# Second attention as a rolling pipeline over batches, with a full-row fill product per head

### Which function is being tuned?

```python
x = x + attn_a(norm(x))      # 16 heads of 16 rows each
x = x + ffn(norm(x))         # MLP and 2048 experts by product keys
x = x + attn_b(norm(x))      # 32 batches, 16 heads of 256 rows, head size 8
x = x + ffn(norm(x))

def attn_b(x):
    qkv = einsum('bse,fe->bsf', x, W_qkv) + b_qkv
    q, k, v = split(qkv.reshape(b, 16, 256, 24), 3, axis=-1)
    w = softmax(einsum('bhqd,bhkd->bhqk', q, k) / sqrt(8))
    context = einsum('bhqk,bhkd->bhqd', w, v).transpose(0, 2, 1, 3).reshape(b, 256, 128)
    return einsum('bse,fe->bsf', context, W_out) + b_out
```

### What does the change do?

- All engines run steps of one shape from k = -2 to 32, unrolled by four in the loop. Head s of batch k's scores goes with the maxima of the head six further on: of batch k + 1 for s < 10, of batch k + 2 for s of 10 and above.
- The turns of q, k and of q with its maxima go between heads (s of 0, 2 and 11), as do the last values products (1, 3), the turns of the context (5, 6, 8), the projection (10), and the copies on DVE and ACT.
- `rows`, `q_x`, `k_xt` get four buffers instead of two, `q_xt` and `q_xt2` two instead of one; the turned q with maxima goes through `ps_g` instead of `ps_pv`.
- Before each head's scores PE multiplies `ident16` (128x128) with 512 columns of `k_xt`, all 128 rows, into the same `ps_w` bank; the scores that follow overwrite it. These are 16 more products per batch, and nothing reads them.
- The two score products and the two maxima products of a head alternate instead of coming in pairs.

```diff
-        q_x = sb("q_x", [P, 2, 2, 16, 32], F16)
+        q_x = sb("q_x", [P, 4, 2, 16, 32], F16)
         k_x = sb("k_x", [P, 2, 16, 32], F16)
-        q_xt = sb("q_xt", [P, 4, 2, P], F16)
-        q_xt2 = sb("q_xt2", [P, 4, 2, P], F16)
-        k_xt = sb("k_xt", [P, 2, 4, 2, P], F16)
+        q_xt = sb("q_xt", [P, 2, 4, 2, P], F16)
+        q_xt2 = sb("q_xt2", [P, 2, 4, 2, P], F16)
+        k_xt = sb("k_xt", [P, 4, 4, 2, P], F16)
...
-        rows = sb_attn("rows", [P, 2, 32, 24])
+        rows = sb_attn("rows", [P, 4, 32, 24])
...
-        def run_deep(eng, begin, step, end):
-            begin(eng)
-            step(eng, 0, 0)
-            step(eng, 1, 1)
-            with eng.Fori(0, (NB - 4) // 2) as i:
-                step(eng, i * 2 + 2, 0)
-                step(eng, i * 2 + 3, 1)
-            step(eng, NB - 2, 0)
-            step(eng, NB - 1, 1)
-            end(eng)
+        LEAD = 6
+        def run_batches(eng, step):
+            for k in range(-2, 2):
+                step(eng, k, k % 4)
+            with eng.Fori(0, (NB - 4) // 4) as i:
+                for n in range(4):
+                    step(eng, i * 4 + 2 + n, (2 + n) % 4)
+            for k in range(NB - 2, NB + 1):
+                step(eng, k, k % 4)
         def at(k, *ks):
             return isinstance(k, int) and k in ks
+        def max_head(k, s):
+            return (1, s + LEAD, is_pair(k, 1)) if s < 16 - LEAD else (2, s + LEAD - 16, is_pair(k, 2))
...
             def step(pool, k, p):
-                if not at(k, NB - 1):
-                    split(pool, 1 - p)
-                if not at(k, 0, 1):
-                    add_bias(pool, k - 2)
-                if not at(k, NB - 1):
-                    split_v(pool, 1 - p)
-            def begin(pool):
-                split(pool, 0)
-                split_v(pool, 0)
-            def end(pool):
-                add_bias(pool, NB - 2)
-                add_bias(pool, NB - 1)
-            run_deep(pool, begin, step, end)
+                if is_pair(k, 2):
+                    split(pool, (p + 2) % 4)
+                if is_pair(k):
+                    split_v(pool, p)
+                if is_pair(k, -1):
+                    add_bias(pool, k - 1)
+            run_batches(pool, step)
...
             def step(dve, k, p):
-                maxes(dve, p, range(0, 2))
-                if not at(k, 0, 1):
-                    normalise_ctx(dve)
-                maxes(dve, p, range(2, 12))
-                if not at(k, 0, 1):
-                    add_x(dve, k - 2)
-                maxes(dve, p, range(12, 16))
-                if not at(k, NB - 1):
-                    copy_qt(dve)
-                put_max(dve, p)
-            def end(dve):
-                for k in (NB - 2, NB - 1):
-                    normalise_ctx(dve)
-                    add_x(dve, k)
-                dve.drain()
-            run_deep(dve, copy_qt, step, end)
+                for s in range(16):
+                    ahead, hd, there = max_head(k, s)
+                    if there:
+                        max_of(dve, p + ahead, hd)
+                    if s == 1 and is_pair(k, 2):
+                        copy_qt(dve, p + 2)
+                    if s == 6 and is_pair(k, -1):
+                        normalise_ctx(dve)
+                    if s == 15 - LEAD and is_pair(k, 1):
+                        put_max(dve, (p + 1) % 4)
+                    if s == 11 and is_pair(k, -1):
+                        add_x(dve, k - 1)
+            run_batches(dve, step)
+            dve.drain()
...
             def step(eng, k, p):
-                for u in range(4):
-                    if not at(k, 0):
-                        exps(eng, u)
-                        if u > 0:
-                            copy_pv(eng, u - 1)
-                    if u == 1 and not at(k, 0, 1):
+                for s in range(16):
+                    if is_pair(k):
+                        exp_of(eng, s)
+                    if s in (0, 4) and is_pair(k, -1):
+                        copy_pv(eng, 2 + s // 4)
+                    if s in (8, 12) and is_pair(k):
+                        copy_pv(eng, s // 4 - 2)
+                    if s == 3 and is_pair(k, 2):
+                        copy_kt(eng, (p + 2) % 4)
+                    if s == 9 and is_pair(k, -1):
                         turn_ctx(eng)
-                if not at(k, NB - 1):
-                    copy_kt(eng, 1 - p)
-                if not at(k, 0):
-                    copy_pv(eng, 3)
-                copy_qt2(eng)
-            def end(eng):
-                turn_ctx(eng)
-                for u in range(4):
-                    exps(eng, u)
-                    if u > 0:
-                        copy_pv(eng, u - 1)
-                copy_pv(eng, 3)
-                turn_ctx(eng)
-            run_deep(eng, lambda eng: copy_kt(eng, 0), step, end)
+                    if s == 13 and is_pair(k, 1):
+                        copy_qt2(eng, p + 1)
+            run_batches(eng, step)
...
-            def turn_next(pe, p):
-                pe.wait_ge(b_split, 1)
-                pe.sem_inc(b_split, -1)
-                turn(q_x[:, p, :, :, :], ps_g16[:, 0, :]).then_inc(b_qt, 1)
-                turn(k_x, ps_g16[:, 1, :]).then_inc(b_kt, 1)
-            def scores_max(hd, p):
+            def scores_max_free(pe):
                 pe.wait_ge(b_smax_free, 1)
                 pe.sem_inc(b_smax_free, -1)
+            def scores_max(hd, p, half):
                 s = 32 * (hd % 4)
-                for half in range(2):
-                    i = mm(pe, ps_sim[:, hd % 2, half * 2 * P:half * 2 * P + 2 * P],
-                           q_xt[s:s + NX, hd // 4, half, :],
-                           k_xt[s:s + NX, p, hd // 4, :, :].rearrange("p s r -> p (s r)"))
-                i.then_inc(b_smax, 1)
-            def scores(hd, p):
+                i = mm(pe, ps_sim[:, hd % 2, half * 2 * P:half * 2 * P + 2 * P],
+                       q_xt[s:s + NX, p % 2, hd // 4, half, :],
+                       k_xt[s:s + NX, p % 4, hd // 4, :, :].rearrange("p s r -> p (s r)"))
+                if half == 1:
+                    i.then_inc(b_smax, 1)
+            def scores_free(pe):
                 pe.wait_ge(b_prob, 1)
                 pe.sem_inc(b_prob, -1)
+            def fill(hd, p):
+                mm(pe, ps_w[:, hd % 2, :], ident16[:, :],
+                   k_xt[:, p, 0:2, :, :].rearrange("p u s r -> p (u s r)"))
+            def scores(hd, p, half):
                 s = 32 * (hd % 4)
-                for half in range(2):
-                    i = mm(pe, ps_w[:, hd % 2, half * 2 * P:half * 2 * P + 2 * P],
-                           k_xt[s:s + NX + 2, p, hd // 4, half, :],
-                           q_xt2[s:s + NX + 2, hd // 4, :, :].rearrange("p s r -> p (s r)"))
-                i.then_inc(b_s, 1)
-            def last_prob(pe):
-                pe.wait_ge(b_prob, 2)
-                pe.sem_inc(b_prob, -2)
-                pe.sem_inc(b_prob, 2)
+                i = mm(pe, ps_w[:, hd % 2, half * 2 * P:half * 2 * P + 2 * P],
+                       k_xt[s:s + NX + 2, p, hd // 4, half, :],
+                       q_xt2[s:s + NX + 2, p % 2, hd // 4, :, :].rearrange("p s r -> p (s r)"))
+                if half == 1:
+                    i.then_inc(b_s, 1)
...
-                turn(q_x[:, p, :, :, :], ps_pv16).then_inc(b_qt2, 1)
-            def all_raw(pe):
-                pe.wait_ge(b_raw, 1)
-                pe.sem_inc(b_raw, -1)
-                for u in range(4):
-                    turn_raw(pe, u)
+                turn(q_x[:, p, :, :, :], ps_g16[:, 0, :]).then_inc(b_qt2, 1)
             def step(pe, k, p):
-                pe.wait_ge(b_qt_copied, 1)
-                pe.sem_inc(b_qt_copied, -1)
-                pe.wait_ge(b_kt_copied, 1)
-                pe.sem_inc(b_kt_copied, -1)
-                scores_max(0, p)
-                scores_max(1, p)
-                if not at(k, 0):
-                    turn_max(pe, 1 - p)
-                    if not at(k, 1):
-                        all_raw(pe)
+                if is_pair(k):
                     pe.wait_ge(b_qt2_copied, 1)
                     pe.sem_inc(b_qt2_copied, -1)
-                for hd in range(16):
-                    if not at(k, 0):
-                        scores(hd, 1 - p)
-                    if hd < 14:
-                        scores_max(hd + 2, p)
-                    if not at(k, 0) and hd > 4 and hd % 4 in (1, 3):
-                        values(pe, hd // 4 - 1, 1 - p, hd % 4 // 2)
-                    if not at(k, 0, 1):
-                        if hd == 6:
-                            turn_ctx(pe)
-                        elif hd == 10:
-                            project(pe)
-                if not at(k, 0, 1):
+                if is_pair(k, -2):
                     pe.wait_ge(b_added, 1)
                     pe.sem_inc(b_added, -1)
-                if not at(k, NB - 1):
-                    turn_next(pe, 1 - p)
-                if not at(k, 0):
```

(172 more changed lines are left out.)

### What did one profiled run look like?

How to read it: one execution, slowest core, us unless ns; L and a number is a source line. 1 busy time by engine, 2 the same in 40 slices (tenths; PEclk the granted TensorE clock), 3 DMA queues, 4 the chain that set the end, 5 groups by cost and what they waited for, 6 DMA issues and landing times. The chain is left out here.

```text
span 2926.5 us, 87466 instructions
## 1 busy us (share of the span) xinstructions
PE 2685.3 (92%) x29840; PEld 2099.4 (72%) x29840; DVE 2219.3 (76%) x6507; ACT 1477.1 (50%) x2693; POOL 1663.0 (57%) x2341
## 2 busy tenths in 40 slices
PE   5779999999999996589999999979999999999997
PEld 4669999999999994233343343338999999999996
DVE  5768888888888885655555555538888888888885
ACT  4545555555555550055555555545555555555553
POOL 2247777777777772211111111117777777777774
PEclk9989999999999998866666666659999999999998
DMA  3000000000000002411111111000000000000002
GB/s 118 0 9 19 18 19 19 19 18 18 18 18 18 18 19 79 119 17 16 16 19 19 16 20 17 11 1 20 18 18 18 18 18 18 18 18 18 18 18 73
DMA packets 168684, 72.38 MB, mean 25 GB/s; under 512 B 141360, under 2 KB 150832, under 8 KB 167728
## 3 DMA queue, kind: packets, MB, share of 16 engines
q1 hardware_dynamic: 168624, 71.61, 10.6%
HBM read 21.24 MB, written 16.78 MB: 13 GB/s over the span
## 5 line engine op out<-in xcount | busy, mean ns | idle before, releaser
L259 PE MATMUL ps_g<-diag,onehot 128*128 128x64 f16 x8192 | 523.0, 246 | 26.8 <-PEq L1230 13.8
L259 PEld LDWEIGHTS ps_g<-diag,onehot 128*128 128x128 f16 x8192 | 476.9, 123 | 51.3 <-issue 47.5
L259 PE MATMUL ps_w<-h_parts,w_high 128*128 128x128 f16 x5120 | 485.9, 219 | 25.9 <-PEq L1206 25.9
L1132 ACT ACTIVATE act<-ps_w 128x512 f32<-128x512 f32 x640 | 380.5, 595 | 225.4 <-ACTq L1131 225.1
L259 PEld LDWEIGHTS ps_pv<-up_rows,hid 128*128 128x128 f32 x4096 | 477.1, 192 | 22.9 <-issue 5.2
L259 PE MATMUL ps_pv<-up_rows,hid 128*128 128x128 f32 x4096 | 478.3, 275 | 4.2 <-PEq L1240 4.1
L259 PE MATMUL ps_w<-h_parts,w_low 128*128 128x128 f16 x2560 | 457.1, 220 | 0.0
L608 DVE TENSOR_REDUCE row_max<-ps_sim 128x2 f32<-128x512 f32 x512 | 334.7, 688 | 137.2 <-DVEq L607 116.5
L259 PEld LDWEIGHTS ps_w<-h_parts,w_high 128*128 128x128 f16 x5120 | 394.4, 98 | 58.7 <-issue 47.0
L962 DVE TENSOR_TENSOR hid<-ps_g,act 128x512 f32<-128x512 f32 x512 | 341.0, 684 | 96.0 <-DVEq L957 96.0
L924 DVE TENSOR_TENSOR onehot<-key_no,y_pair_t 128x4096 f16<-128x4096 f16 x128 | 401.8, 3139 | 10.3
(11 more groups left out here) (131 smaller groups left out, 4912.6 us busy)
## 6 DMA issues: line engine op xcount, KB each, us to landing
diag<-w_parts_t SPq DMA_DIRECT2D x512, 64.0 KB, 2.0
qkv_scratch<-qkv_sb SPq DMA_DIRECT2D x32, 384.0 KB, 2.5
rows<-qkv_scratch SPq DMA_DIRECT2D x32, 384.0 KB, 4.5
x_all<-in_x SPq DMA_DIRECT2D x4, 1024.0 KB, 11.2
out_x<-x_all SPq DMA_DIRECT2D x1, 4096.0 KB, 11.1
w_full<-in_down_t SPq DMA_DIRECT2D x1, 1024.0 KB, 6.3
up_rows<-in_up_rows SPq DMA_DIRECT2D x1, 1024.0 KB, 15.1
wq_rows<-in_wq_rows SPq DMA_DIRECT2D x1, 256.0 KB, 3.8
```

Of the source, the lines that this page charges most:

```text
L259: return pe.matmul(o, l, r, start=start, stop=stop)
L1132: return eng.activation(act[:, p, c:c + 4, :].rearrange("p c t -> p (c t)"), ps_w[:, b % 2, :], ACT.Silu)
```

### How long did it take before?

| what | value |
|---|---|
| median of 3 runs | 2926.24 us (2926.14 to 2929.76) |
| profiled execution, its own time | 2928.25 us |
| its span in the profile | 2926.5 us |
| mean granted TensorE clock | 0.895 of full speed |
| PE, DVE, ACT, POOL busy | 92%, 76%, 50%, 57% of the span |
| slices 17 to 26 of 40 (most of attn_b) | PE 9, DVE 5 to 6, ACT 5, PEclk 6 (tenths) |

### What was predicted before the run?

PE, mostly through its low clock, was taken to bound attn_b: 13.6 us of PE work plus 3 us of fills, about 17 instead of 22.02 us per batch, 33 x 5 = 165 us less, minus a little: 2765 us, range 2700 to 2870.

### Did it help?

New time over old: 0.9752, so faster.

| what | before | after |
|---|---|---|
| median | 2928.0 us (2926.14 to 2930.47, 4 runs) | 2854.8 us (2852.68 to 2859.95, 4 runs) |
| ratio, 95% interval | | 0.9752 (0.9735 to 0.9769) |
| span of the profiled execution | 2926.5 us | 2853.3 us |
| mean granted clock of the span | 0.895 | 0.973 |

The kernel became 73 us faster. The stages ahead of attn_b and the one behind it show the same busy times within some 3 us, so the difference lies in attn_b, which runs from about 1222 us to 1958 us before and to 1888 us after.

A forecast was written before the change was run, and what follows sets the result against it.

The forecast's parts named there:

- That the clock bounds the stage, and that the change would raise it: attn_b: PE busy 20.55 of 22.02 us at clock 0.66; 16 full-row products hold 1.00, PE work at most 13.6 us.
- What the order does: attn_b, between batches: rolling order removes the 2.56 us gap, partly work that only moves; gives back 2 us if clock low.
- The price of a fill at full clock: attn_b: a 512-column fill costs at most 0.38 us, more likely 0.2; 3 us more per batch, 16.6 in all.
- the forecast gain of 161: Whole kernel: 33 periods x 5 = 165 us less, minus a little for the slow stage start, giving 2765 us.
- The stage's start and the stops: attn_b's start: stays slow, taking a little off the 165 us gain, no size given; stops not mentioned.
- The way to the other side: attn_b: clock stays near 0.6, fills cost 6 us per batch, order returns 2; 3058 us; chance of slower 0.14.

### Why was the prediction right and wrong?

**That the clock bounds the stage, and that the change would raise it: right.** The prediction read from a batch of 22.02 us, 20.55 us of it PE at a mean clock of 0.66, that PE bounded attn_b through its clock, and that 16 full-row products per batch would bring the clock to 1.00. After the change it was 1.00 in the steady batches, and the batch took 19.07 us although its fills take 5 of them. That is the main cause of the 73 us. It is shown by a run as well: with the same fills over 26 rows of the array instead of 128, PE was busy for 99.96 of 100 us at a clock of 0.50, and the kernel took 3144.8 us instead of 2854.8. The prediction put this on the fills alone, and there it was wrong, as the next step shows.

The Trainium skill, "TensorE: Matmul & The Clock Gate", section "Part 1: The HAM clock gate", says that "the default state is throttled, and activity releases the throttle", with the two levels of 1.2 and 2.4 GHz. The traces agree in the two levels (0.50 and 1.00). But a PE that the profile calls busy is not enough as activity: with the 26-row fills it was 100% busy and throttled.

**What the order does: mis-seen.** The prediction took the rolling order as a side gain, a gap of 2.56 us between batches of which some would go, and as 2 us per batch given back if the clock stayed low. Neither part of the change is faster alone. With the order alone the kernel took 2971.8 us and with the fills alone in the old order 3032.7 us, against 2929.1 us before. Without fills, the clock fell from 0.66 to 0.50 and the batch grew from 22.0 to 24.0 us; the likely reason is that the order spreads the full-row turns, beside which the clock had been up for a part of each batch. With fills in the old order, the clock fell again behind the passes between batches, and a batch took 20.24 or 29.5 us, depending on it. Together, fills lift the clock and the rolling order keeps it there: over the stage it was 0.52 with the order alone, 0.76 with the fills alone and 0.94 with both. Which part of the order does it, the pass without a break, the spread turns or the products in alternation, no run takes apart.

**The price of a fill at full clock: too low, the term that failed.** The prediction put 0.2 us on a fill of 512 columns, for which its rows gave no more than a bound of 0.38; that made about 3 us per batch beside 13.6 us of other PE work, and a batch of 17 us. In the trace a fill takes 0.31 us from its start to that of the next product, 5.0 us per batch; the rest of PE's work is 13.0 us and its idle time 1.0. So the 2 us more of the fills are nearly the whole step from 17 to 19.07 us, and over 31 intervals that step is 64 of the 88 us that are missing from the forecast gain of 161. From start to start, fills of 256, 512 and 1024 columns per head take 0.21, 0.31 and 0.53 us, so 256 columns are 0.10 to 0.11 us and another 0.1 us comes on top at every length. It comes where a full-row product gives way to a 26-row one: of the two fills of the double length, the second starts 0.22 us behind the first and the scores 0.31 us behind the second (why was not isolated). No run has a batch at full clock without fills, so what a fill costs in all was not measured by itself. That these fills are on the path was also seen by their length: at full clock the batch took 17.86, 19.07 and 21.98 us with 256, 512 and 1024 columns per head.

**The stage's start and the stops: left out.** The prediction spoke of a slow start but gave it no number. The first batch ended 18.0 us later than before. With the order alone it ended 12.2 us later, so most of this is the order; the rest came with the fills, in a stretch where the clock stayed at 0.50 until about 1280 us. With fills of double length the clock was up at about 1255 us, and the first batch ended 12.9 us later than before. Two stops of about 3.6 us, followed by 14 and 10 us at the lower clock, took 14.8 us. Both lie where the loop, now four batches long, starts again, as do three with the 26-row fills, and with fills of double length six of seven passes begin with one. They come with fetches of instructions. The packets of the instruction queue rose from 35 to 56 over the kernel; with the rolling order alone, which has the same loop of four batches and no stop, they were 37, and with double fills 93. In the changed kernel three of them fall within 7 us around each stop, six more in the 75 us after the first, and none in the 160 us from there to the second:

```profile
DMA packets 3, 0.05 MB, mean 7 GB/s; under 512 B 0, under 2 KB 0, under 8 KB 0
...
q8 instruction: 3, 0.05, 3.5%
```

These are all the DMA packets of the stretch from 1449 to 1456 us. The Trainium skill, "Runtime: NRT & Kernel Launch", section "Instruction fetch mechanics", says that a taken branch to instructions outside the window that is held makes the engine wait until they have been fetched by DMA. The places of the stops and the packets around them agree with that. No run removed the fetches alone, and why only every third pass of the changed kernel's loop has one stays open; that it takes the fills' 64 products in the loop is shown by the kernel without them, which has no stop.

**The way to the other side: too mild.** The prediction gave 3058 us, 26 us per batch, for a clock that stays low with the fills in: 6 us for the fills and 2 us back from the order. The nearest case is that of the 26-row fills, which took 3144.8 us, 29.0 us per batch. The order did not give 2 us back but cost 2, and these fills cost 5.0; full-row fills of 512 columns at a clock that is low throughout were not measured, but two batches with fills of 256 at 0.50 took 28.04 us each.

### What carries over to other kernels?

- Where PE seems full with products of few rows, read the granted clock of one period before anything else. A product over all 128 rows that computes nothing can pay for itself, here 5 us of fills per batch for a fall from 22 to 19 us, but only where little lets the clock drop again. Try the fill and the rolling order together: the order by itself lost 43 us, the fill by itself 104 us.
- Price such a product by its start-to-start distance at full clock among its neighbours, not by its columns, and price it again at the lower clock for the stage's start and behind every stop.
- A shorter fill is cheaper in the steady state but slower to bring the clock back. With 256 columns a batch was 1.2 us shorter, but behind stops of some 4 us the clock stayed low for 72 and 41 us instead of 14 and 10. The kernel was 24 us longer in the median, with its four times from 2848.4 to 2902.5 us against 2852.7 to 2860.0.
- Before a loop body is made longer, look for packets of the instruction queue at the starts of its passes: two stops that came with them took 14.8 us here.

### What did the hardware show that was not expected?

- A PE without any idle time ran at the lower clock for a whole stage (0.50 over 100 us, 99.96 us busy) while its fills, scores and maxima used 24 to 26 rows. With fills of 128 rows the clock was 1.00.
- Both clocks can hold over whole batches for the same instruction stream. With half-length fills, batches of 17.86 us at 1.00 and of 28.04 us at 0.50 followed each other in one run, and the low ones began behind a stop.
- A score product and a maxima product on different row groups start 0.01 us apart and cost no more than one: from fill to fill are 0.64 us with both, and 0.64 us also at the stage's end, where scores run without maxima:

```profile
1877.45 0.39 PE L258 MATMUL ps_w<-k_xt,ident 128*128 128x512 f16 x1
1877.77 0.39 PE L258 MATMUL ps_w<-q_xt,k_xt 26*128 26x256 f16 x2
1878.09 0.39 PE L258 MATMUL ps_w<-k_xt,ident 128*128 128x512 f16 x1
```
